# Placing each half of the tokens earlier, splitting the shared expert's batches in two, and writing the expert tile loops out

## The diff under test

The placing of a share in the first mixture moves into the loop that normalises and routes the batches: the first share is placed at step 7, when the logits of batches 0 to 3 are copied, the second at step 11. The gate weights leave the placing and are computed after both (the sigmoid with them). The scatter of the first three tiles goes ahead of the last normalisation on GpSimd. The shared expert runs for batches 0 to 3 in the same loop, from step 8 on, with its products on VectorE, its silu and its output copy on ScalarE; batches 4 to 7 run on TensorE after the last expert slot, and their products and output copies stand in the combining loop ahead of steps 0, 1 and 2 (two batches at step 2). The gather of a batch into the buffer that also holds the shared expert's input waits for that batch's up product. The slot loops of both mixtures are written out, each slot's expert number is read once, and the load of the second share's first rows comes after a store that stood behind it in the kernel before. The rest of the diff makes the share sizes a class, the waits follow it, and the second mixture's weights are computed after its second choice.

```diff
+        def late(act, s):
+
+            for b in late_at(s):
+                shared_out(act, b)
+                if b + 1 < BATCH:
+                    shared_silu(act, b + 1)
...
+        PLACE_LAG = 4
+        UP_B, DOWN_B = 4, 3
+        UP_LAG = 8
+        EARLY = 4
+
...
+        def front_vector(v, gated):
+            branch, fresh = {}, {}
+            v.sem_inc(sg("hs_ready"), 1)
+            for s in range(EARLY + UP_LAG + 2):
+                if s < BATCH:
+                    gated(s)
+                    branch[s] = moments(v, s * TPB, (s + 1) * TPB, eps=rms_eps)
+                if 0 <= s - 1 < BATCH:
+                    b = s - 1
+                    four = slice(b * TPB, (b + 1) * TPB)
+                    n_normed[0] += 1
+                    v.wait_ge(sg("normed"), n_normed[0])
+                    vdo(v, nc.vector.tensor_tensor(xres[:, four, :], xres[:, four, :], o_all[:, four, :], ALU.add))
+                    stats(v, xres, b)
+                    fresh[b] = moments(v, b * TPB, (b + 1) * TPB)
+                if 0 <= s - PLACE_LAG < BATCH:
+                    logits_out(v, 0, s - PLACE_LAG)
+                if 0 <= s - UP_LAG - 2 < EARLY:
+                    shared_product(v, s - UP_LAG - 2)
+                h = places_at(0, s, PLACE_LAG)
+                if h is not None:
+                    v.wait_ge(sg("lg_out"), SHARES[0].b[h + 1])
+                    place0_keys(v, h)
+                    for step in PLACING:
+                        step(v, 0, h)
+            asked_of["memory"] = (branch, fresh)
+            v.wait_ge(sg("pr_ready"), 1)
+            for h in range(SHARES[0].n):
+                weights(v, 0, h)
+
+        def shared_product(v, b):
+            v.wait_ge(sg("sgs_ready"), b + 1)
+            if b >= 2:
+                v.wait_ge(sg("sd_done"), b - 1)
+            nc.vector.tensor_tensor(hs[:, b % 2], sgs[:, :, :], bank[:, UP_B + 2:UP_B + 4, :],
+                                    ALU.mult).then_inc(sg("hs_ready"), 1)
+
...
+        def shared_silu(act, b):
+            act.wait_ge(sg("su_done"), b + 1)
+            act.wait_ge(sg("hs_ready"), b + 1)
+            nc.scalar.activation(sgs[:, :, :], bank[:, UP_B:UP_B + 2, :], ACT.Silu).then_inc(sg("sgs_ready"), 1)
+
+        def shared_out(act, b):
+            act.wait_ge(sg("sd_done"), b + 1)
+            nc.scalar.activation(o_all[:, b * TPB:(b + 1) * TPB, :],
+                                 bank[:, DOWN_B, :].rearrange("p (j c) -> p j c", j=TPB), ACT.Identity
+                                 ).then_inc(sg("acc_ready"), 1)
+
+        def shared_up(pe, b):
+            for c in range(4):
+                if c == 0 and b >= 1:
+                    pe.wait_ge(sg("sgs_ready"), b)
+                if c == 2:
+                    pe.wait_ge(sg("hs_ready"), b + 1)
+                i = nc.tensor.matmul(bank[:, UP_B + c, :], experts_up[:, EXPERTS, c * P:(c + 1) * P],
+                                     xt_all[:, b * SEQ:(b + 1) * SEQ], start=True, stop=True)
+            i.then_inc(sg("su_done"), 1)
+
+        def shared_down(pe, b):
+            pe.wait_ge(sg("hs_ready"), b + 2)
+            if b >= 1:
+                pe.wait_ge(sg("acc_ready"), b)
+            for j in range(TPB):
+                for m in range(2):
+                    i = nc.tensor.matmul(bank[:, DOWN_B, j * P:(j + 1) * P], hs[:, b % 2, m, j * P:(j + 1) * P],
+                                         experts_down[:, EXPERTS, m, :], start=(m == 0), stop=(m == 1))
+            i.then_inc(sg("sd_done"), 1)
+
+        def late_at(s):
+
+            return range(EARLY + s, EARLY + s + 1) if s < 2 else range(EARLY + 2, BATCH) if s == 2 else ()
+
+        def late_tensor(pe):
+
+            pe.wait_ge(sg("y_out"), SLOTS)
+            pe.wait_ge(sg("hT_in"), SLOTS)
+            shared_up(pe, EARLY)
+            for b in range(EARLY, BATCH):
+                if b + 1 < BATCH:
+                    shared_up(pe, b + 1)
+                shared_down(pe, b)
+            pe.wait_ge(sg("acc_ready"), BATCH)
+
+        def front_scalar(act):
+            branch, fresh = asked_of["memory"]
+            for s in range(EARLY + UP_LAG + 4):
+                if 0 <= s - 1 < BATCH:
+                    act.wait_ge(sg("rstd_ready"), branch[s - 1])
+                    layer_norm(o_all, o_all, s - 1).then_inc(sg("normed"), 1)
+                if 0 <= s - 2 < BATCH:
+                    act.wait_ge(sg("rstd_ready"), fresh[s - 2])
+                    layer_norm(rows, xres, s - 2).then_inc(sg("xa_ready"), 1)
+                if 0 <= s - 3 < BATCH:
+                    b = s - 3
+                    act.wait_ge(sg("xa_turned"), b + 1)
+                    nc.scalar.activation(turned(0, b), bank[:, T0, :], ACT.Identity).then_inc(sg("xb_ready"), 1)
+                if 0 <= s - UP_LAG - 1 < EARLY:
+                    shared_silu(act, s - UP_LAG - 1)
+                if 0 <= s - UP_LAG - 4 < EARLY:
+                    shared_out(act, s - UP_LAG - 4)
+            act.wait_ge(sg("lg_out"), BATCH)
+            nc.scalar.activation(pr[:, :, :], lg[:, :, :], ACT.Sigmoid).then_inc(sg("pr_ready"), 1)
+
+        def front_tensor(pe):
+            pe.wait_ge(sg("experts_in"), 32)
+            pe.wait_ge(sg("o_gated"), TPB)
+            for s in range(2, EARLY + UP_LAG + 3):
+                if 0 <= s - 3 < BATCH:
+                    b = s - 3
+                    pe.wait_ge(sg("xb_ready"), b + 1)
+                    if b >= 1:
+                        pe.wait_ge(sg("lg_out"), b)
+                    logits(pe, 0, b, L0B)
+                if 0 <= s - 2 < BATCH:
+                    b = s - 2
+                    pe.wait_ge(sg("xa_ready"), b + 1)
+                    if b >= 1:
+                        pe.wait_ge(sg("xb_ready"), b)
+                    turn(pe, 0, b)
+                if 0 <= s - UP_LAG - 3 < EARLY:
+                    shared_down(pe, s - UP_LAG - 3)
+                h = places_at(0, s, PLACE_LAG)
+                if h is not None:
+                    rank(pe, 0, h)
+                if 0 <= s - UP_LAG < EARLY:
+                    pe.wait_ge(sg("o_gated"), GROUPS * TPB)
+                    shared_up(pe, s - UP_LAG)
+
+        def front_gpsimd(pool):
+
+            for s in range(BATCH + 1):
+                flow_gpsimd(s, False)
+                if s == BATCH - 1:
+                    scatter_tiles(pool, 0, 0, SHARES[0].t[0], SHARES[0].t[0] + 3, [rows, rows])
+            scatter_tiles(pool, 0, 0, SHARES[0].t[0] + 3, SHARES[0].t[1], [rows, rows])
+            for h in range(1, SHARES[0].n):
+                scatter_tiles(pool, 0, h, SHARES[0].t[h], SHARES[0].t[h + 1], [rows, rows])
+
...
-        PLACING = (first_choice, second_choice, weights, count_rows, sorted_places, tile_experts)
-
+        PLACING = (first_choice, second_choice, count_rows, sorted_places, tile_experts)
+
...
-        def shared_tensor(pe):
-            pe.wait_ge(sg("experts_in"), 32)
-            pe.wait_ge(sg("o_gated"), GROUPS * TPB)
-
-            def up(b):
-                pe.wait_ge(sg("hs_ready"), b + 1)
-                for c in range(4):
-                    i = nc.tensor.matmul(bank[:, c, :], experts_up[:, EXPERTS, c * P:(c + 1) * P],
-                                         xt_all[:, bass.ds(b * SEQ, SEQ)], start=True, stop=True)
-                i.then_inc(sg("su_done"), 1)
-
-            def down(b, p):
-                pe.wait_ge(sg("hs_ready"), b + 2)
-                pe.wait_ge(sg("acc_ready"), b + 1)
-                for j in range(TPB):
-                    for m in range(2):
-                        i = nc.tensor.matmul(bank[:, 4 + p, j * P:(j + 1) * P], hs[:, p, m, j * P:(j + 1) * P],
-                                             experts_down[:, EXPERTS, m, :], start=(m == 0), stop=(m == 1))
-                i.then_inc(sg("sd_done"), 1)
-
-            up(0)
-            for b in range(BATCH):
-                if b + 1 < BATCH:
-                    up(b + 1)
-                down(b, b % 2)
-                if b in (0, 3):
-                    rank(pe, 0, b // 3)
-
...
-            steps = [(h, step) for h in range(2) for step in PLACING]
-            upto = (0, 2, 5, 7, 8, 10, 12, 12, 12)
-            for b in range(BATCH):
-                v.wait_ge(sg("sgs_ready"), b + 1)
-                v.wait_ge(sg("acc_ready"), b + 1)
-                nc.vector.tensor_tensor(hs[:, b % 2], sgs[:, :, :], bank[:, 2:4, :], ALU.mult).then_inc(sg("hs_ready"), 1)
-                for h, step in steps[upto[b]:upto[b + 1]]:
-                    if step is first_choice:
-                        place0_keys(v, h)
-                    step(v, 0, h)
-
...
+                if n == 0 and t % TPB == 0:
+                    pool.wait_ge(sg("su_done"), t // TPB + 1)
...
-        def tiles_on(eng, slot):
-
-            for m in range(ROUND):
-                slot(m, m, 0)
-            with eng.Fori(1, SLOTS // ROUND) as r:
-                for m in range(ROUND):
-                    slot(r * ROUND + m, m, r)
```

(145 more changed lines are left out.)

233 lines of the change are left out of this document (93 added, 140 removed).

## The program it belongs to

```python
def _L0_ffn_ref(x, gate_w, beta, gate_proj_w, up_proj_w, down_proj_w, shared_gate_w, shared_up_w, shared_down_w):
    xt = x.reshape(-1, H0)                      # 4096 tokens of 128
    logits = xt @ gate_w.T                      # 8 experts
    _, idx = jax.lax.top_k(logits + beta, K)    # K = 2
    probs = jax.nn.sigmoid(jnp.take_along_axis(logits, idx, axis=-1))
    c = jnp.zeros((B, E), xt.dtype).at[jnp.arange(B)[:, None], idx].add(probs)
    h = jax.nn.silu(einsum('bh,ehm->bem', xt, gate_proj_w)) * einsum('bh,ehm->bem', xt, up_proj_w)   # m = 256
    combined = jnp.einsum('beh,be->bh', jnp.einsum('bem,emh->beh', h, down_proj_w), c)
    sh = jax.nn.silu(einsum('bh,ehm->bem', xt, shared_gate_w)) * einsum('bh,ehm->bem', xt, shared_up_w)
    shared_out = jnp.einsum('bem,emh->beh', sh, shared_down_w).sum(axis=1)
    return (combined + shared_out).reshape(B0, S0, H0)
...
x = x + layernorm(memory(layernorm(x)))          # a chunked gradient memory, 8 batches of 512 tokens
x = x + layernorm(_L0_ffn_ref(layernorm(x)))     # above
x = x + layernorm(scan(layernorm(x)))            # a state-space scan
x = x + layernorm(mixture1(layernorm(x)))        # top 2 of 8 experts by softmax, no shared expert
```

## Baseline

| what | value |
|---|---|
| median of three timed executions | 1140.87 us (1140.22 to 1144.42) |
| the profiled execution, its own time | 1141.99 us |
| its span in the profile | 1140.2 us |
| TensorE busy / VectorE / ScalarE / GpSimd | 68% / 64% / 49% / 51% |
| chain that ended last, by line | expert up L1220 6%, expert down L1238 3%, gather L1091 3%, scatter L1078 2% |
| expert slots of the first mixture | 323 to 466 us |
| expert slots of the second mixture | 939 to 1085 us |

### One profiled run, no edit

One profiled execution on the slowest core, in us unless ns is written; L12 is line 12 of the kernel. 1 busy time (PEld: TensorE's weight loads), 2 busy tenths in 40 slices (PEclk: granted clock), 3 DMA queues, 4 the chain that ended last, 5 costly groups with the idle time before them and its releaser, 6 DMA issues. The chain is left out here.

```text
span 1140.2 us, 16348 instructions
## 1 busy us (share of the span) xinstructions
PE 772.5 (68%) x3624; PEld 435.5 (38%) x3625; DVE 724.9 (64%) x2047; ACT 560.7 (49%) x1297; POOL 585.8 (51%) x639
## 2 busy tenths in 40 slices
PE   3583888558869999336628888888835209999900
PEld 3321555354546666212203333333314206666600
DVE  5667888666413333568659999999969633333363
ACT  1251111562235555237667777777745315555563
POOL 2102442341774063477308788888856577217164
PEclk9885555659979999766859899989965558999955
DMA  9300000000133243411000000000000013324222
GB/s 343 97 1 0 2 0 1 0 1 10 54 97 109 74 123 107 147 28 28 1 1 0 1 0 0 0 0 0 0 1 0 26 56 121 96 83 125 77 78 79
DMA packets 69854, 56.02 MB, mean 49 GB/s; under 512 B 5680, under 2 KB 65072, under 8 KB 69168
## 3 DMA queue, kind: packets, MB, share of 16 engines
q1 hardware_dynamic: 61328, 35.18, 10.3%
q0 software_dynamic: 8192, 16.79, 5.2%
q10 hardware_dynamic: 288, 3.54, 0.7%
HBM read 29.27 MB, written 26.21 MB: 49 GB/s over the span
## 5 line engine op out<-in xcount | busy, mean ns | idle before, releaser
L1091 POOL DMA_INDIRECT big<-made_rows,row_of x128 | 125.5, 981 | 181.6 <-DMA made_rows<-scratch 140.8
L1654 POOL TENSOR_TENSOR scratch<-scratch 128x512 f32<-128x512 f32 x128 | 160.7, 1270 | 77.6 <-DVE scratch L1568 38.6
L1274 DVE TENSOR_TENSOR scratch<-scratch,bank 128x256 f32<-128x256 f32 x160 | 67.3, 421 | 207.6 <-ACT scratch L1256 206.6
L1220 PE MATMUL bank<-experts_up,scratch 128*128 x320 | 168.8, 610 | 0.0
L1078 POOL DMA_INDIRECT sorted_rows<-big,row_of x128 | 123.7, 966 | 80.4 <-issue 37.8
L1568 DVE TENSOR_TENSOR_SCAN scratch<-bank,scratch 128x512 f32<-128x512 f32 x128 | 152.9, 1210 | 0.0
L1672 PE MATMUL bank<-scratch,pk 128*128 128x512 f32 x256 | 141.4, 636 | 1.3 <-POOL scratch L1654 0.5
L186 POOL TENSOR_TENSOR rstd<-var,pow_c 128x4 f32<-128x4 f32 x72 | 78.2, 1085 | 81.0 <-DVE var L169 45.4
L1617 ACT ACTIVATE bank<-big,scratch 128x512 f32 (+1 forms) x128 | 88.4, 691 | 55.3 <-DVE scratch L1568 54.8
L1256 ACT ACTIVATE scratch<-bank 128x256 f32<-128x256 f32 x160 | 61.3, 383 | 97.7 <-PE bank L1220 97.7
L1238 PE MATMUL bank<-experts_down,scratch 128*128 x640 | 98.8, 277 | 0.2
(11 more groups left out here) (263 smaller groups left out, 1507.9 us busy)
## 6 DMA issues: line engine op xcount, KB each, us to landing
scratch<-sorted_rows SPq DMA_DIRECT2D x40, 256.0 KB, 2.9
made_rows<-scratch SPq DMA_DIRECT2D x40, 256.0 KB
sorted_rows<-zeros SPq DMA_DIRECT2D x2, 2560.0 KB, 25.0
experts_up<-up ACTq DMA_DIRECT2D x1, 2304.0 KB, 10.1
xres<-x SPq DMA_DIRECT2D x4, 512.0 KB, 9.1
sorted_rows<-big,row_of POOLq DMA_INDIRECT x128, 2.2
big<-made_rows,row_of POOLq DMA_INDIRECT x128, 2.6
experts_up<-up SPq DMA_DIRECT2D x1, 2048.0 KB, 8.6
```

Source lines behind the costliest of these rows:

```text
L1091: nc.gpsimd.indirect_dma_start(dst[k][:, t, :], None, made_d[n][h][:, :], bass.IndirectOffsetOnAxis(ap=row_of[:, k, t:t + 1], axis=0)).the ...
L1220: nc.tensor.matmul(bank[:, GU + o, :], xT2[:, o, :], experts_up[:, e, :], start=True, stop=True).then_inc(sg("gu_done"), 1)
L1654: nc.gpsimd.tensor_tensor(yc8[:, s % 8], sta[:, s % 4], cs[:, s % 4], ALU.mult).then_inc(sg("yc_ready"), 1)
```

## Expected

The prediction took the path to be placing, scatter, first slot, bounded by when each stage begins. Terms -20 (earlier slots), -13 (loops), +4 (loads) and +9 (late batches) sum to -20 us: 1121 us, range 1109 to 1133.

## Measured

Faster: a run takes 0.83% less time than it did.

| kernel | median us | ratio to the kernel before (95%) |
|---|---|---|
| before | 1140.84 | 1 |
| changed | 1132.83 (1129.22 to 1133.41) | 0.9917 (0.9887 to 0.9946) |

A forecast was written before the change was run, and what follows sets the result against it.

The forecast's parts named there:

- The earlier placing starts the scatter 22 us earlier: First mixture: placing begun at 246 us, estimated at 10 us, lets the scatter start near 256 us instead of 278.3.
- So the first slot begins some 20 us earlier, as the early batches of the shared expert should just be through: Before the first mixture's slots: normalisation between scatters takes back about 2 us; early batches at 6.07 us each just finish.
- Written-out loops give 13 us: Slot loops of both mixtures: 1.6 us per round boundary, four boundaries in each, 13 us less when written out.
- A load behind a store costs 4 us: Second share's load in the slot loops: up to a slot or two late, 2 us per mixture, 4 in all.
- The late batches cost 9 us: Shared expert's four late batches: 24 us of work, partly hidden by the gather; 9 us reach the end.
- The slower end, 35 to 40 us for the late batches: Late batches pass TensorE, ScalarE, VectorE in turn at half pace; time near 1147 us; chance of slower 0.04.

## Review

### Why the gain came out at 8 us and not 20

The main cause: what the earlier placing won ahead of the slots, 13.75 us and not 20, was lost again behind the last slot, 14.76 us and not 9, to the shared expert's four late batches. What is left of the gain comes from the slot loops written out, 15.0 us, less 5.1 for one load in each mixture that now stands behind a store. With the loops alone written out, the kernel before took 1126.73 us (ratio 0.986, 0.9842 to 0.9879), the whole change 1132.83 (0.9917, 0.9887 to 0.9946).

Point by point:

- **The earlier placing starts the scatter 22 us earlier.** Right within 2 us: it started at 257.6 us instead of 278.3, 20.7 us earlier.
- **So the first slot begins some 20 us earlier, as the early batches of the shared expert should just be through.** This step failed: the slot began 13.75 us earlier, at 309.3 us, while the loads of its rows were issued at 301.2. TensorE was still in the early batches' down products: the four batches, 24 us at the old pace, took from 263.1 to 309.3 us. VectorE's placing of the second share stood between the second and the third product of those batches; TensorE idled 5.75 us, its granted clock was 0.50 (1.2 GHz) from 295 to 305 us, and the down products took 3.75 us instead of 1.95. With that placing moved behind the fourth product the down products took 2.02 us, the first slot began at 304.2 us, waiting for its rows alone, and the time was 1125.94 us (ratio 0.987, 0.9847 to 0.9892). In the order of the changed kernel the margin is so thin that the clock decides: in two other traces with the same instructions up to the first slot the clock was back at 1.00 in time, and the slot waited for its rows alone and began at 301.4 us (the late batches left out) and 305.2 (only TensorE's part of them kept).
- **Written-out loops give 13 us.** Right in kind, somewhat small: the boundaries had cost 7.0 us in the first mixture and 8.0 in the second by the starts of the slots, and none is left. The Trainium skill ("Runtime: NRT & Kernel Launch", Instruction fetch mechanics) says that a taken branch to a place outside the window of fetched instructions stalls the engine until that place is fetched, one reason why kernels unroll where they can; the trace agrees in direction, with 1.6 to 2.1 us for each of the eight boundaries, though no run here parts the branch from the second reading of the expert's number.
- **A load behind a store costs 4 us.** Right in kind, at 5.1: the 41st slot, the first on the second share's rows, came 2.67 us late in the first mixture and 2.43 in the second. With the load back ahead of the store both waits were gone.
- **The late batches cost 9 us.** The term was mis-sized: from the copy of the last slot's result to the combining of the last batch the stretch grew from 74.68 to 89.44 us, so 14.76. With these batches left out it was 74.28, and with TensorE's part of them kept 75.72. So it is not TensorE's work, 21 us without the waits for the others, which the gather does hide, but the silu, product and output copy: they stand in ScalarE's and VectorE's order ahead of the normalisations and the combining, and there they wait for TensorE, up to 9.05 us for one output copy and 7.08 for one product. The normalisations of the first two batches, which the next steps of GpSimd and VectorE wait for, began 19.2 and 37.0 us after the last slot's result, against 7.6 and 17.4 in the kernel before and 8.6 and 18.4 with TensorE's part alone. The last combining waits in both kernels for the last gather, which stands on GpSimd behind the statistics of earlier batches; measured from the last slot's result, it came 14.1 us later.
- **The slower end, 35 to 40 us for the late batches.** It didn't come: the stretch grew by 14.76 us. The late batches' up products took 3.70 us at the full clock at first, as before, and the first ones followed each other at 7.1 us instead of 6.07, not at half the pace. Of the 19.6 us by which the second normalisation was late, 4.9 were regained by the combining of the last batch; what regained them was not separated. By the prediction's own terms this end was 1147 to 1152 us and not near 1147 alone.

The sum of what was measured in the two traces is -13.75 for the first slot, -15.0 for the boundaries, +5.1 for the loads, +14.76 for the late batches, and about +0.3 for the rest, -8.6 us in all.

Keeping all eight batches in front is no way out in this order: with them there the late loss was gone (75.02 us), but the first slot began at 328.3 us, and the time was 1145.6 us (ratio 1.0027, 1.0005 to 1.0049). So giving the split up does not recover the loss. The waits suggest that the late steps would cost less elsewhere in the two orders, but no run kept them and moved them.

### What to carry to other kernels

Work that moves behind a stage is free only on engines whose next step doesn't wait for it: ask of each engine what stands behind the moved steps in its own order and what those steps wait for, not only whether the busiest engine has room. When a start is moved forward, look for the next thing that becomes last, here a tail of TensorE work behind another engine's long piece. A change of several parts is measured part by part: one part can carry more than the whole.

### What was not expected of the hardware

The same instructions ahead of the first slot ran at either level of TensorE's granted clock: all of the last three down products took 3.75 us, at 0.50, in the changed kernel and in the one with the load put back ahead of the store, one of three 3.53 us with only TensorE's part of the late batches kept, and none with the late batches left out (2.02 us each, at 1.00); each time behind an idle stretch of TensorE of 5.47 to 5.75 us. That moved the first slot between 301.4 and 309.3 us, together with a start of the scatter that differed by 2.7 us. The Trainium skill ("TensorE: Matmul & The Clock Gate", Part 1: The HAM clock gate) says that the number of matmuls that run at the slow clock when a kernel starts varies from run to run of one kernel. These traces, in mid-kernel and of different kernels with the same instructions up to there, vary in the same way: three, one and none of three down products. The executions of the changed kernel without late batches spread over 12.5 us, those of the kernel before with written-out loops over 2 us; only one execution of each has a trace, so that the clock makes this spread is not shown.
